# A two-layer AdaLN kernel: where the first attention's clears, plain scores, modulation rows, weight loads and value products stand

## The chip, the cores and the metric

The kernel runs on one core of one Trainium2 chip. The metric is the device time of one execution in microseconds (us); lower is better. The engines are TensorE (PE, with weight loads shown apart as PEld), VectorE (DVE), ScalarE (ACT), GpSimd (POOL) and SyncE (SP), which issues the DMA transfers. Each works through a list of its own in order, and waits on semaphores.

## What is computed

Two layers over x of 8 batches, 256 tokens, 128 features, all in float32. Each layer normalises, scales and shifts by rows that come from a small conditioning vector (AdaLN), adds attention through a gate, and does the same with a feed-forward part. Only the first attention is touched:

```python
q = proj(Wq, bq)
k = proj(Wk, bk)
v = proj(Wv, bv)
scale = 1.0 / np.sqrt(Dh).astype(np.float32)
energy = jnp.einsum('bhsd,bhtd->bhst', q, k) * scale
attn = jax.nn.softmax(energy, axis=-1)
out = jnp.einsum('bhst,bhtd->bhsd', attn, v)
out = out.transpose(0, 2, 1, 3).reshape(B, S, D)
return out @ Wo.T + bo
```

There are 16 heads of 8 features. Behind it come a mixture of experts with a shared part, then the second layer with a block-sparse attention and a quantised feed-forward part.

## The kernel before

**Front.** The tokens go through in four chunks of 512 (two batches each). For each chunk DVE takes the moments (L504 to L518), POOL the inverse root (L475), DVE normalises (`normal`, L523), PE transposes (L595), ACT modulates into `hT` (L643), PE projects queries and keys (L603) and values (L615), ACT copies queries and keys out (`qk_out`, L651) and DVE the values with their bias (`values`, L554). Queries and keys are then spread by DMA, eight transfers of 64 KB for each chunk (`sp_heads`, L409), into `qp` and `kp`, where each head has 32 rows: 8 features, one row for its maximum (in `qp`) or a one (in `kp`), and zeros that clears have put there (L469, L482, L558, L657). `qk_out(c)` for c of 2 and 3 waits until the heads of chunk c - 2 have landed. `v_lo` and `v_hi` hold the values with a column of ones (L476 to L478).

**Modulation rows.** One product (L587), a copy (L661) and small DVE steps (`mod_rows`, L537 to L545) make four rows and an output bias for each batch; they go to HBM (L421) and come back broadcast to 128 rows for all batches at once (`bc` by L425, `h` by L428).

**Groups.** A group is four heads of one batch; a batch has four, in the order GROUPS. "Plain" (nat) scores (L677) are there for the row maxima alone (DVE reduces them, L829); the maxima are transposed (L751), copied by ACT with the sign changed (L882), and sent by SP as one more row into `qp` (`sp_rows`, L416). The transposed scores (L686) then come out with the maximum subtracted; ACT takes the exponential (L891); PE multiplies with the values (`pe_values`, L736). Plain scores run one batch ahead: `pe_scores(group, phase)` issues two fills of transposed scores of this group and two of plain scores of the group four on; each kind has three PSUM banks, so that a fill waits for the third fill before it to have been read. Each float32 product shows as two PE records. Behind a batch's groups come: copy out (L898), transpose (L760), division (`dve_normalise`, L838 and L840), transpose (L768), copy (L903), output product (L775), gate (L850), and POOL's addition to x (L495). All of these, and the maxima, share one PSUM bank (`ps_m`) in the order of MISC.

**SP's order.** SP issues in one list: ones, heads of chunks 0 and 1, modulation rows out, row of maxima (0, 0), heads 2, row (0, 1), heads 3, modulation rows in, the output weights in eight pieces (L402), row (1, 0), and so on with expert weights in between. The weights of what follows are waited for together, when the shared part of the mixture begins.

Of the kernel before, what the change touches and what calls it, by code (L numbers as in the profile page):

```python
# [57 lines left out]
def build(nc, x_in, ct_in, wmod_in, wattn0_in, bcol_in, brow_in, wattn1_in, router_in, wsh_in, wshd_in,  # L58
          wgu_in, wdn_in, ffn_up_in, ffn_down_in, out):
    with ExitStack() as ctx:  # L60
# [73 lines left out]
        modr_t = [prob[i][:, 0:2 * P] for i in range(2)]  # L134
# [63 lines left out]
        s_in = sems("in", "ct wmod wmod1 wmod_rows attn bias brow wo")  # L198
# [150 lines left out]
        V_BANK = [ps_pv, ps_m]  # L349
# [22 lines left out]
        def sp_front_loads(sp):  # L372
# [7 lines left out]
            sp.dma_start(wattn[0][:, 0:3, :], wattn0_in[:, 0:3, :]).then_inc(s_in["attn"], 16)  # L380
# [42 lines left out]
        def sp_mod_rows_in(sp):  # L423
            sp.wait_ge(l0["row_stored"], 16)
            sp.dma_start(bc[:].rearrange("p b k e -> p b (k e)"),  # L425
                         mod_dram[:, 0:4 * P].unsqueeze(0).to_broadcast([P, NB, 4 * P])).then_inc(l0["rows_in"], 16)
# [4 lines left out]
        def sp_attention(sp):
# [1685 lines left out]
```

## Time and profile before

| | us |
|---|---|
| median of 3 runs | 554.91 |
| lowest and highest run | 552.7 and 557.54 |
| profiled execution | 555.19 |
| its span, first to last instruction | 553.4 |

PE is busy 405.2 us of the span, DVE 312.4, ACT 219.1, POOL 119.5; the mean granted clock of PE is 0.850. A row of the timeline gives the start, the duration, engine, line and operation, what it writes and reads, the count, and in brackets the idle time of the engine before it with what ended it. A row of windows gives the stretch, its length, the busy us (and instructions) of PE, PEld, DVE, ACT and POOL in this order, PE's granted clock as a share of full speed, the busy share of the DMA engines and the GB/s they moved. A row of the chain of work that ended last gives start, share on the chain, and what it was.

### The profile page before, as it was taken

What the parts mean: (1) busy time and instruction counts of PE and PEld (TensorE: products, weight loads), DVE (VectorE), ACT (ScalarE), POOL (GpSimd) and SP (SyncE); (2) the same over time, 40 slices, a digit from 0 to 9 for tenths busy, and PEclk for the clock granted to TensorE, in tenths of its full rate; (3) what the DMA queues carried; (4) which work ended last, traced back from release to release, by engine and by line L of the source; (5) the groups of instructions that cost most, each with busy time, mean ns of one, the idle gap of its engine ahead of it and who ended that gap; (6) DMA issues with size and microseconds to landing.
All of it is one profiled execution on the core that took longest, in us unless ns stands there. A gap on an engine that the chain in (4) does not pass through costs nothing.

```text
span 553.4 us, 10823 instructions
## 1 busy us (share of the span) xinstructions
PE 405.2 (73%) x4190; PEld 269.5 (49%) x4191; DVE 312.4 (56%) x622; ACT 219.1 (40%) x411; POOL 119.5 (22%) x132
## 2 busy tenths in 40 slices
PE   4598969999999881897788773605779873666756
PEld 1365545555555540564556663503456652344545
DVE  6965426666666404646334439465357762478881
ACT  5313435555555540332113220503445542568541
POOL 4700030000000004000740007840000113154542
PEclk9975779999999986889799995755779995689995
DMA  5402631110111062000123321100000000000000
GB/s 133 67 12 43 124 113 40 40 41 4 39 41 50 8 223 61 1 0 1 43 74 93 103 68 34 42 1 0 4 2 4 4 4 1 0 1 20 14 16 28
DMA packets 22390, 22.11 MB, mean 40 GB/s; under 512 B 2432, under 2 KB 17280, under 8 KB 22344
## 3 DMA queue, kind: packets, MB, share of 16 engines
q1 hardware_dynamic: 21320, 19.36, 13.5%
q0 software_dynamic: 1024, 2.10, 1.3%
q8 instruction: 33, 0.54, 0.4%
q14 instruction: 13, 0.11, 0.1%
HBM read 12.78 MB, written 6.31 MB: 34 GB/s over the span
## 4 chain that ended last, share of the span: by engine, by line
PE 52%; DVE 18%; ACT 11%; issue 7%; POOL 6%; SPq 4%; DMA 2%; DVEq 1%; ACTq 0%; POOLq 0%
PE ps L686 9%; PE ps L677 6%; PE ps L736 5%; PE ps L1105 5%; POOL arena L1064 4%; PE ps L1250 3%; ACT arena L891 3%; PE ps L1097 2%; PE ps L1419 2%; DVE h L523 2%; SPq L402 2%; POOL lnt L294 2%; DVE arena L1930 1%; DVE arena L1926 1%; PE ps L1433 1%
## 5 line engine op out<-in xcount | busy, mean ns | idle before, releaser
L829 DVE TENSOR_REDUCE arena<-ps 128x2 f32<-128x512 f32 x128 | 83.2, 688 | 57.3 <-PE ps L677 56.5
L686 PE MATMUL ps<-arena 32*128 32x256 f32 x512 | 91.8, 430 | 15.6 <-ACT arena L891 10.1
L891 ACT ACTIVATE arena<-ps 128x512 f32<-128x512 f32 x128 | 69.7, 595 | 65.6 <-PE ps L686 65.5
L677 PE MATMUL ps<-arena 32*128 32x256 f32 x512 | 94.2, 445 | 2.0 <-DVE arena L829 2.0
L686 PEld LDWEIGHTS ps<-arena 32*128 32x128 f32 x512 | 60.5, 200 | 41.4 <-ACT arena L891 23.6
L677 PEld LDWEIGHTS ps<-arena 32*128 32x128 f32 x512 | 60.8, 206 | 7.7 <-DVE arena L829 5.0
L736 PE MATMUL ps<-arena 128*9 128x256 f32 (+1 forms) x512 | 35.6, 397 | 0.0
L1105 PE MATMUL ps<-hT,weights 128*128 128x512 f32 (+1 forms) x64 | 33.4, 659 | 0.0
L495 POOL TENSOR_TENSOR x<-x,arena 128x256 f32<-128x256 f32 x8 | 5.8, 722 | 127.0 <-DVE arena L850 127.0
L1064 POOL DMA_INDIRECT arena<-slot_results,arena x16 | 20.5, 1279 | 54.2 <-DMA slot_results<-arena 49.7
L1778 PE MATMUL ps<-wmod,arena 128*128 128x352 f32 x64 | 24.1, 526 | 4.4 <-ACT arena L1848 3.6
L1056 POOL DMA_INDIRECT slots<-arena x16 | 15.7, 984 | 48.5 <-DVE arena L1043 43.9
L1097 PEld LDWEIGHTS ps<-weights,arena 128*128 128x128 f32 x128 | 17.2, 201 | 16.2 <-issue 12.8
L1097 PE MATMUL ps<-weights,arena 128*128 128x128 f32 x128 | 18.3, 289 | 8.9 <-DVE arena L1146 8.9
L1146 DVE TENSOR_TENSOR arena<-arena,ps 128x512 f32<-128x512 f32 x16 | 11.0, 686 | 24.5 <-ACT arena L1130 24.1
L1130 ACT ACTIVATE arena<-ps 128x512 f32<-128x512 f32 x16 | 9.6, 597 | 36.3 <-PE ps L1105 36.3
L1616 POOL TENSOR_TENSOR x<-x,arena 128x256 f32<-128x256 f32 x8 | 5.8, 724 | 83.6 <-DVE arena L1583 83.6
L1419 PE MATMUL ps<-wattn,h 128*32 128x128 f32 x512 | 19.0, 292 | 6.6 <-ACT arena L1513 3.6
L1798 PE MATMUL ps<-weights,arena 128*128 128x128 f32 (+1 forms) x96 | 15.5, 321 | 10.0 <-ACT arena L1871 10.0
L1250 PE MATMUL ps<-weights,arena 128*128 x64 | 17.9, 402 | 6.2 <-DVE arena L1299 3.1
L1798 PEld LDWEIGHTS ps<-weights,arena 128*128 128x128 f32 (+1 forms) x96 | 13.8, 225 | 12.4 <-ACT arena L1871 12.4
L1778 PEld LDWEIGHTS ps<-wmod,arena 128*128 128x128 f32 x64 | 13.1, 215 | 12.9 <-ACT arena L1848 6.4
(263 smaller groups left out, 764.5 us busy)
## 6 DMA issues: line engine op xcount, KB each, us to landing
arena<-arena SPq DMA_DIRECT2D x34, 64.0 KB
bc<-mod_rows SPq DMA_DIRECT2D x1, 2048.0 KB, 11.0
weights<-in_wgu SPq DMA_DIRECT2D x4, 512.0 KB, 4.0
slots<-zeros SPq DMA_DIRECT2D x8, 256.0 KB, 6.2
arena<-slots SPq DMA_DIRECT2D x16, 128.0 KB, 2.2
slot_results<-arena SPq DMA_DIRECT2D x16, 128.0 KB, 1.8
x<-in_x SPq DMA_DIRECT2D x4, 256.0 KB, 4.9
weights<-in_wdn SPq DMA_DIRECT2D x2, 512.0 KB, 5.4
```

The source lines that it names most:

```text
L677: return pe.matmul(NAT_BANK[(4 * group + j) % 3][:, qt * SEQ:(qt + 1) * SEQ], qp[32 * r_:32 * r_ + 32, b // 2, g, at + qt * P:at + (qt + 1 ...
L686: return pe.matmul(T_BANK[(4 * group + r_) % 3][:, kt * SEQ:(kt + 1) * SEQ], kp[32 * r_:32 * r_ + 32, b // 2, g, at + kt * P:at + (kt + 1) ...
L736: mm = pe.matmul(ps_pv[32 * r_:32 * r_ + wide, hf * SEQ:(hf + 1) * SEQ], v[:, TPB * b + kt, 4 * hf + r_, :], prob[(4 * group + r_) % 8][:, ...
L829: dve.tensor_reduce(by_head[:, :, NAT_ROWS[j], g2], NAT_BANK[fill % 3].rearrange("p (t k) -> p t k", t=TPB), AX_X, ALU.max).then_inc(s["na ...
L891: act.activation(prob[fill % 8], T_BANK[fill % 3], ACT.Exp, scale=SCALE).then_inc(s["exp"], 1)
L1064: pool.indirect_dma_start(gathered[:, t, :], None, y_dram, bass.IndirectOffsetOnAxis(ap=pos_i[:, t:t + 1], axis=0)).then_inc(m["gathered"] ...
L1097: mm = pe.matmul(ps_pv[:, k * P:(k + 1) * P], shT[f][:, k * P:(k + 1) * P], w_shd[:, f, :], start=f == 0 and k == 0, stop=f == FT - 1, ski ...
L1105: mm = pe.matmul(ps_t[f % 2][:, a * 512:(a + 1) * 512], w_sh[:, a, f * P:(f + 1) * P], hT[:, ds(512 * c, 512)], start=True, stop=True)
L1250: mm = pe.matmul(G_BANK[p][:, k, :], slot_T[p][:, k, :], w[k], start=True, stop=True)
L1419: mm = pe.matmul(B_KV[32 * a:32 * a + 32, i * P:(i + 1) * P], h_sel[:, at:at + BLK], wattn[1][:, 2, :], start=True, stop=True)
L1778: mm = pe.matmul(FGU[:, n, a, 0:W1], xT[t % 2][:, n * P:(n + 1) * P], wuT[:, a * W1:(a + 1) * W1], start=True, stop=True)
L1798: mm = pe.matmul(F_Y[:, n, :], aT[t % 2][0:w, n, c, :], wdT[0:w, t, c, :], start=c == 0, stop=c == 2)
```

## The change

The clears of `v_lo`, `v_hi`, `qp` and `kp` on POOL wait until all four chunks are normalised. The plain scores of batch 0 (groups 0 to 3) leave the head of `pe_attention` and stand between the chunks' transposes and projections in `pe_front`, with DVE's reduces between its `values`; the PSUM banks of the front are handed out so that this fits. The modulation-row product, its copy and the DVE steps move to the end of the front, and the attention's groups wait for the copy. The rows come back batch by batch, with the expert weights in smaller pieces; POOL adds the output bias batch by batch. The output weights come in natural order with the other attention weights in one load, and `dve_normalise` writes the heads in that order, in four instructions. `pe_values` runs one key tile of 128 at a time: the first between the two score phases, the second behind them. Constants of semaphores follow. The diff, shortened:

```diff
...
 T_BANK = [ps[:, 3 + i, :] for i in range(3)]
-V_BANK = [ps_pv, ps_m]
+TR_BANK = [ps[:, i, :] for i in (0, 1, 5, 5)]
+QK_BANK = [[ps[:, i, :] for i in pair] for pair in ((2, 3), (4, 5), (3, 4), (3, 4))]
+V_BANK = [ps[:, i, :] for i in (6, 7, 6, 6)]
 GROUPS = (1, 0, 3, 2)
...
     sp.dma_start(wmod[:, 0, 0:2, :], wmod_in[:, 0, 0:2, :]).then_inc(s_in["wmod"], 16)
-    sp.dma_start(wattn[0][:, 0:3, :], wattn0_in[:, 0:3, :]).then_inc(s_in["attn"], 16)
+    sp.dma_start(wattn[0][:], wattn0_in).then_inc(s_in["attn"], 16)
...
-def sp_output_weights(sp):
-
-    for f in range(2):
-        by_head = wattn0_in[64 * f:64 * f + 64, 3, :].rearrange("(j r d) n -> j r d n", j=2, r=4)
-        for r_ in range(4):
-            at = 64 * f + 16 * r_
-            sp.dma_start(wattn[0][at:at + 16, 3, :], by_head[:, r_]).then_inc(s_in["wo"], 16)
...
-def sp_mod_rows_in(sp):
-    sp.wait_ge(l0["row_stored"], 16)
-    sp.dma_start(bc[:].rearrange("p b k e -> p b (k e)"),
-                 mod_dram[:, 0:4 * P].unsqueeze(0).to_broadcast([P, NB, 4 * P])).then_inc(l0["rows_in"], 16)
-    sp.wait_ge(l0["tr"], NCHUNK)
-    sp.dma_start(h[:, 0:NB, :], mod_dram[:, 4 * P:5 * P].unsqueeze(0).to_broadcast([P, NB, P]))\
-      .then_inc(l0["rows_in"], 16)
+def sp_mod_rows_in(sp, b):
+
+    if b == 0:
+        sp.wait_ge(l0["row_stored"], 16)
+        sp.wait_ge(l0["tr"], NCHUNK)
+    for dst, k in ((bc[:, b].rearrange("p k e -> p (k e)"), slice(0, 4 * P)), (h[:, b, :], slice(4 * P, 5 * P))):
+        sp.dma_start(dst, mod_dram[b, k].unsqueeze(0).to_broadcast([P, k.stop - k.start])).then_inc(l0["rows_in"][b % 2], 16)
...
     sp_heads(sp, 1)
-    sp_mod_rows_out(sp)
     sp_rows(sp, 0, 0)
...
             sp_heads(sp, 3)
-            sp_mod_rows_in(sp)
-            sp_output_weights(sp)
-        if 1 <= b < 5:
-            e = slice(4 * b - 4, 4 * b)
+            sp_mod_rows_out(sp)
+        if b >= 1:
+            sp_mod_rows_in(sp, b - 1)
+            e = slice(2 * b - 2, 2 * b)
             sp.dma_start(w_gu[:, e, :], wgu_in[:, e, :]).then_inc(moe["weights"], 16)
-        elif b == 5:
-            sp.dma_start(w_sh, wsh_in).then_inc(moe["weights"], 16)
-            sp.dma_start(w_router, router_in).then_inc(moe["weights"], 16)
-        elif b == 6:
-            sp.dma_start(w_shd, wshd_in).then_inc(moe["weights"], 16)
-            sp.dma_start(wmod[:, 1], wmod_in[:, 1]).then_inc(s_in["wmod1"], 16)
         if b + 1 < NB:
             sp_rows(sp, b + 1, 0)
+        if b == 4:
+            sp.dma_start(w_router, router_in).then_inc(moe["weights"], 16)
+            sp.dma_start(w_shd, wshd_in).then_inc(moe["weights"], 16)
+        elif 5 <= b < 7:
+            f = slice(256 * (b - 5), 256 * (b - 4))
+            sp.dma_start(w_sh[:, :, f], wsh_in[:, :, f]).then_inc(moe["weights"], 16)
+    sp_mod_rows_in(sp, NB - 1)
+    sp.dma_start(w_gu[:, 14:16, :], wgu_in[:, 14:16, :]).then_inc(moe["weights"], 16)
+    sp.dma_start(wmod[:, 1], wmod_in[:, 1]).then_inc(s_in["wmod1"], 16)
     for n in range(2):
...
-WEIGHT_LOADS = 9
+WEIGHT_LOADS = 14
...
         pool.tensor_tensor(lnt[:, 7, ts], lnt[:, 6, ts], half[:, ts], op=ALU.pow).then_inc(s["root"], 1)
+    pool.wait_ge(s["xn"], NT)
     pool.memset(v_lo[:, :, :, DH:DH + 1], 1.0).then_inc(s["v_one"], 1)
...
     s = l0
-    pool.wait_ge(s["rows_in"], 32)
-    pool.wait_ge(s["xn"], NT)
     for b in range(NB):
+        pool.wait_ge(s["rows_in"][b % 2], 32 * (b // 2 + 1))
         xs = x[:, TPB * b:TPB * (b + 1), :]
         pool.tensor_tensor(xs, xs, h[:, b:b + 1, :].to_broadcast([P, TPB, P]), op=ALU.add).then_inc(s["biased"], 1)
-    pool.wait_ge(s["biased"], NB)
-    for b in range(NB):
+        pool.wait_ge(s["biased"], b + 1)
         pool.wait_ge(s["misc_read"], MISC["wo", b, 0] + 1)
-        xs = x[:, TPB * b:TPB * (b + 1), :]
         pool.tensor_tensor(xs, xs, y_att[b % 2], op=ALU.add).then_inc(s["y_added"], 1)
...
     values(1)
-    mod_rows()
+    dve_max(dve, 0)
+    dve_max(dve, 1)
     values(2)
+    dve_max(dve, 2)
+    dve_max(dve, 3)
     values(3)
+    mod_rows()
...
         pe.wait_ge(s_in["wmod_rows"], 16)
+        pe.wait_ge(s["v_sb"], NCHUNK)
...
         pe.wait_ge(s["xn"], 4 * c + 4)
-        if c >= 2:
-            pe.wait_ge(s["hT"], 2 * c - 2)
+        if c == 2:
+            pe.wait_ge(s["qk_sb"], 4)
+        if c == 3:
+            pe.wait_ge(s["hT"], 6)
         for t in range(4):
-            tr = pe.transpose(ps_nat[c % 2][:, t * P:(t + 1) * P], h[:, 4 * c + t, :], ident[:])
+            tr = pe.transpose(TR_BANK[c][:, t * P:(t + 1) * P], h[:, 4 * c + t, :], ident[:])
...
         if c >= 2:
-            pe.wait_ge(s["qk_sb"], 2 * c - 2)
+            pe.wait_ge(s["qk_sb"], 2 * c)
         for side in range(2):
-            pe.matmul(ps[:, 2 + 2 * (c % 2) + side, :], wattn[0][:, side, :], hT[:, 512 * c:512 * (c + 1)],
+            pe.matmul(QK_BANK[c][side], wattn[0][:, side, :], hT[:, 512 * c:512 * (c + 1)],
...
     def project_v(c):
-        if c == 0:
-            pe.wait_ge(s["row_copy"], 1)
         if c == 1:
...
         if c >= 2:
-            pe.wait_ge(s["v_sb"], c - 1)
+            pe.wait_ge(s["v_sb"], (1, 3)[c - 2])
         for t in range(4):
             at = 512 * c + t * P
-            mm = pe.matmul(V_BANK[c % 2][:, t * P:(t + 1) * P], hT[:, at:at + P], wattn[0][:, 2, :],
+            mm = pe.matmul(V_BANK[c][:, t * P:(t + 1) * P], hT[:, at:at + P], wattn[0][:, 2, :],
...
     transposed(0)
-    mod_rows()
     pe.wait_ge(s_in["attn"], 16)
...
     project_qk(1)
-    transposed(2)
     project_v(1)
+    transposed(2)
     project_qk(2)
+    pe_scores(pe, 0 - 4, 0)
+    pe_scores(pe, 0 - 4, 1)
     transposed(3)
     project_v(2)
+    pe_scores(pe, 1 - 4, 0)
+    pe_scores(pe, 1 - 4, 1)
+    pe_scores(pe, 2 - 4, 0)
+    pe.wait_ge(s["v_sb"], 2)
+    pe_max_T(pe, 0, 0)
+    pe_scores(pe, 2 - 4, 1)
     project_qk(3)
+    pe_scores(pe, 3 - 4, 0)
     project_v(3)
+    pe_scores(pe, 3 - 4, 1)
+    mod_rows()
...
     modulate(0)
-    act.wait_ge(mod[0]["col_mm"], 2)
-    act.activation(modr[0:NB, 0:4 * P], ps_pv[0:NB, :], ACT.Copy).then_inc(s["row_copy"], 1)
...
     modulate(3)
+    act_max_out(act, 0, 0)
     qk_out(3)
+    act.wait_ge(mod[0]["col_mm"], 2)
+    act.activation(modr[0:NB, 0:4 * P], ps_pv[0:NB, :], ACT.Copy).then_inc(s["row_copy"], 1)
...
-def pe_values(pe, group):
+def pe_values(pe, group, kt):
     s = l0
...
     hf, jj = divmod(GROUPS[gi], 2)
-    if gi == 0 and b:
+    if gi == 0 and b and kt == 0:
         pe.wait_ge(s["o_read"], b)
     v, wide = (v_hi, 17 + DH) if jj else (v_lo, DH + 1)
-    for kt in range(TPB):
-        for r_ in range(4):
-            if kt == 0:
-                pe.wait_ge(s["exp"], 4 * group + r_ + 1)
-            mm = pe.matmul(ps_pv[32 * r_:32 * r_ + wide, hf * SEQ:(hf + 1) * SEQ],
-                           v[:, TPB * b + kt, 4 * hf + r_, :], prob[(4 * group + r_) % 8][:, kt * SEQ:(kt + 1) * SEQ],
-                           start=jj == 1 and kt == 0, stop=jj == 0 and kt == 1, skip_group_check=True)
-    mm.then_inc(s["pv"], 1)
+    for r_ in range(4):
+        if kt == 0:
+            pe.wait_ge(s["exp"], 4 * group + r_ + 1)
+        mm = pe.matmul(ps_pv[32 * r_:32 * r_ + wide, hf * SEQ:(hf + 1) * SEQ],
+                       v[:, TPB * b + kt, 4 * hf + r_, :], prob[(4 * group + r_) % 8][:, kt * SEQ:(kt + 1) * SEQ],
+                       start=jj == 1 and kt == 0, stop=jj == 0 and kt == 1, skip_group_check=True)
+    if kt == 1:
+        mm.then_inc(s["pv"], 1)
...
     pe.wait_ge(s["hT"], 2 * NCHUNK)
-    pe.wait_ge(s["qk_sb"], 2 * NCHUNK - 3)
-    for gi in range(4):
-        pe_scores(pe, gi - 4, 0)
-        if gi == 2:
-            pe.wait_ge(s["v_sb"], NCHUNK)
-            pe_max_T(pe, 0, 0)
-        pe_scores(pe, gi - 4, 1)
...
     pe.wait_ge(s["v_one"], 3)
+    pe.wait_ge(s["row_copy"], 1)
     for b in range(NB):
...
             pe_scores(pe, group, 0)
+            if group:
+                pe_values(pe, group - 1, 0)
             pe_scores(pe, group, 1)
...
             if group:
-                pe_values(pe, group - 1)
+                pe_values(pe, group - 1, 1)
             if gi == 2 and b + 1 < NB:
...
             if b and gi == 3:
-                if b == 1:
-                    pe.wait_ge(s_in["wo"], 16 * 8)
                 pe_out(pe, b - 1)
-    pe_values(pe, 4 * NB - 1)
+    pe_values(pe, 4 * NB - 1, 0)
+    pe_values(pe, 4 * NB - 1, 1)
...
     dve.wait_ge(s["den"], b + 1)
-    dve.tensor_tensor(o_nat.rearrange("p t (n c) -> p t n c", c=DH), m[:, :, :, 0:DH],
-                      dn.unsqueeze(3).to_broadcast([P, TPB, H, DH]), ALU.mult).then_inc(s["misc_read"], 1)
+    out_by = o_nat.rearrange("p t (f j r d) -> p t f j r d", f=2, j=2, r=4)
+    by_row = m.rearrange("p t (f r j) c -> p t f j r c", f=2, j=2)
+    dn_by = dn.rearrange("p t (f r j) -> p t f j r", f=2, j=2)
+    for f in range(2):
+        for j in range(2):
+            ins = dve.tensor_tensor(out_by[:, :, f, j], by_row[:, :, f, j, :, 0:DH],
+                                    dn_by[:, :, f, j].unsqueeze(3).to_broadcast([P, TPB, 4, DH]), ALU.mult)
+    ins.then_inc(s["misc_read"], 1)
...
     dve.wait_ge(s["misc_mm"], MISC["wo", b, 0] + 1)
-    if b == 0:
-        dve.wait_ge(s["rows_in"], 32)
...
 def dve_attention(dve):
-    for gi in range(4):
...
     act.wait_ge(s["pv"], 4 * b + 4)
+    if b == 0:
+        act.wait_ge(s["row_done"], 7)
...
```

## Rows read from the trace of the kernel before

**Rows 1.** Windows by stage: us, busy by engine (instructions), PE clock, DMA share, GB/s.

```profile
0.00:17.30 17.30, 9.34 (x30) 4.82 (x32) 12.61 (x63) 9.64 (x12) 8.12 (x17) 1.00 0.48 121
17.30:26.70 9.40, 3.60 (x18) 1.99 (x16) 9.40 (x6) 3.00 (x6) 8.68 (x5) 0.92 0.53 63
...
38.70:47.70 9.00, 8.22 (x36) 4.90 (x34) 5.32 (x9) 0.37 (x1) 0.00 (x0) 0.51 0.10 18
47.70:62.40 14.70, 13.52 (x96) 8.46 (x96) 7.05 (x11) 6.14 (x10) 0.00 (x0) 0.50 0.37 58
...
70.70:76.10 5.40, 0.03 (x1) 0.04 (x1) 0.00 (x0) 0.00 (x0) 1.72 (x3) 0.71 0.58 175
...
80.80:190.70 109.90, 103.50 (x1225) 63.70 (x1226) 69.11 (x124) 61.01 (x121) 4.33 (x6) 1.00 0.11 32
```

**Rows 2.** Timeline, 16 to 25 us, normalisation, clears and the copy of queries and keys.

```profile
16.51 0.88 DVE L554 TENSOR_TENSOR arena<-ps,brow 128x128 f32<-128x128 f32 x4
...
17.04 1.95 POOL L478 MEMSET arena<- 128x2048 f32 x1
17.30 9.33 DVE L523 TENSOR_SCALAR h<-x,lnt 128x128 f32<-128x128 f32 x4
...
18.95 7.03 POOL L482 MEMSET arena<- 128x2048 f32 x4
...
24.05 1.26 ACT L651 ACTIVATE arena<-ps,bcol 128x512 f32<-128x512 f32 x2 [4.84 <-DMA arena<-arena]
```

**Rows 3.** Timeline, the modulation-row product.

```profile
9.12 1.88 PE L587 MATMUL ps<-wmod,sc 128*8 128x512 f32 x2
```

**Rows 4.** Timeline of DVE, reduces of plain scores, a pair a row.

```profile
37.50 1.29 DVE L829 TENSOR_REDUCE arena<-ps 128x2 f32<-128x512 f32 x2 [0.21 <-PE ps L677]
...
39.00 1.53 DVE L829 TENSOR_REDUCE arena<-ps 128x2 f32<-128x512 f32 x2 [0.21 <-PE ps L677]
...
41.01 1.53 DVE L829 TENSOR_REDUCE arena<-ps 128x2 f32<-128x512 f32 x2 [0.49 <-PE ps L677]
```

**Rows 5.** Timeline, the first two groups with transposed scores.

```profile
48.16 0.63 PE L686 MATMUL ps<-arena 32*128 32x256 f32 x1
...
50.47 1.28 ACT L891 ACT_TABLE_LOAD   x1 [7.73 <-PE ps L686]
...
59.84 1.92 PE L736 MATMUL ps<-arena 128*25 128x256 f32 x16
...
61.69 0.79 PE L686 MATMUL ps<-arena 32*128 32x256 f32 x1
```

**Rows 6.** SP's issues on the timeline, then the chain that ended last.

```profile
44.14 6.66 SPq L409 DMA_DIRECT2D arena<-arena  x8
...
62.84 5.91 SPq L402
...
73.33 2.69 DMA arena<-arena
```

**Rows 7.** Chain that ended last, one group of the steady part.

```profile
105.20 0.20 PE ps L686
...
105.86 0.61 ACT arena L891
...
108.22 0.98 PE ps L736 x16
```

**Rows 8.** Timeline of the same group.

```profile
105.98 1.29 DVE L829 TENSOR_REDUCE arena<-ps 128x2 f32<-128x512 f32 x2 [1.11 <-PE ps L677]
...
106.72 0.48 PE L677 MATMUL ps<-arena 32*128 32x256 f32 x1
```

**Rows 9.** Chain, the first and last of 25 runs of values, four a batch.

```profile
80.84 0.98 PE ps L736 x16
...
190.75 0.98 PE ps L736 x16
```

**Rows 10.** Page, costliest groups: busy us, mean ns, idle before.

```profile
L686 PEld LDWEIGHTS ps<-arena 32*128 32x128 f32 x512 | 60.5, 200 | 41.4 <-ACT arena L891 23.6
```

More of the change, by code:

```diff
@@ L133, in build @@
         ones_t = r.take(512)
-        modr_t = [prob[i][:, 0:2 * P] for i in range(2)]
+        modr_t = [o_sb[:, 2 * P * i:2 * P * (i + 1)] for i in range(2)]
         STACKS_AT, STACKS_END = 7168, 15360
@@ L196, in sems @@
             return {**named, **{n + "0": start.get(n, 0) for n in named}}
-        s_in = sems("in", "ct wmod wmod1 wmod_rows attn bias brow wo")
+        s_in = sems("in", "ct wmod wmod1 wmod_rows attn bias brow")
         s_x = [sem(f"in_x{c}") for c in range(NCHUNK)]
@@ L339, in build @@
         moe["gathered"] = [sem(f"moe_gathered{p}") for p in range(2)]
-        l0 = sems("l0", "stat fold root xn tr hT ones v_one zero qk_mm qk_sb v_mm v_sb nat_mm nat_read "
-                  "t_mm exp pv o_read misc_mm misc_read den y_added biased row_copy row_done row_stored "
-                  "rows_in")
+        l0 = sems("l0", "stat fold root xn tr hT v_one zero qk_mm qk_sb v_mm v_sb nat_mm nat_read "
+                  "t_mm exp pv o_read misc_mm misc_read den y_added biased row_copy row_done row_stored")
+        l0["rows_in"] = [sem(f"l0_rows_in{p}") for p in range(2)]
         l0["loaded"] = [sem(f"l0_loaded{c}") for c in range(NCHUNK)]
@@ L390, in sp_ones @@
             if n == 0:
-                sp.wait_ge(s["ones"], 1)
+                sp.wait_ge(s_id, 3)
             sp.wait_ge(s["zero"], 4 * n + 4)
@@ L421, in sp_mod_rows_out @@
             sp.dma_start(mod_dram, modr[0:NB, :]).then_inc(l0["row_stored"], 16)
-        def sp_mod_rows_in(sp):
-            sp.wait_ge(l0["row_stored"], 16)
-            sp.dma_start(bc[:].rearrange("p b k e -> p b (k e)"),
-                         mod_dram[:, 0:4 * P].unsqueeze(0).to_broadcast([P, NB, 4 * P])).then_inc(l0["rows_in"], 16)
-            sp.wait_ge(l0["tr"], NCHUNK)
-            sp.dma_start(h[:, 0:NB, :], mod_dram[:, 4 * P:5 * P].unsqueeze(0).to_broadcast([P, NB, P]))\
-              .then_inc(l0["rows_in"], 16)
+        def sp_mod_rows_in(sp, b):
[3 more added lines that the diff above has]
+            for dst, k in ((bc[:, b].rearrange("p k e -> p (k e)"), slice(0, 4 * P)), (h[:, b, :], slice(4 * P, 5 * P))):
+                sp.dma_start(dst, mod_dram[b, k].unsqueeze(0).to_broadcast([P, k.stop - k.start]))                  .then_inc(l0["rows_in"][b % 2], 16)
         def sp_attention(sp):
@@ L469, in pool_front @@
             pool.memset(qp[:, 0], 0.0).then_inc(s["zero"], 1)
-            pool.memset(ones_t, 1.0).then_inc(s["ones"], 1)
+            pool.memset(ones_t, 1.0).then_inc(s_id, 1)
             pool.wait_ge(s_half, 1)
@@ L548, in values @@
                 dve.wait_ge(s["v_mm"], c + 1)
-                src = V_BANK[c % 2].rearrange("p (t f j r d) -> p t f j r d", t=4, f=2, j=2, r=4)
+                src = V_BANK[c].rearrange("p (t f j r d) -> p t f j r d", t=4, f=2, j=2, r=4)
                 bias = brow[:, 0, :].rearrange("p (f j r d) -> p f j r d", f=2, j=2, r=4)
@@ L570, in dve_front @@
             values(1)
+            dve_max(dve, 0)
+            dve_max(dve, 1)
+            values(2)
+            dve_max(dve, 2)
+            dve_max(dve, 3)
+            values(3)
             mod_rows()
-            values(2)
-            values(3)
         def pe_front(pe):
@@ L627, in pe_front @@
             project_qk(1)
+            project_v(1)
             transposed(2)
-            project_v(1)
             project_qk(2)
+            pe_scores(pe, 0 - 4, 0)
+            pe_scores(pe, 0 - 4, 1)
             transposed(3)
             project_v(2)
+            pe_scores(pe, 1 - 4, 0)
[4 more added lines that the diff above has]
+            pe_scores(pe, 2 - 4, 1)
             project_qk(3)
+            pe_scores(pe, 3 - 4, 0)
             project_v(3)
+            pe_scores(pe, 3 - 4, 1)
+            mod_rows()
         def act_front(act):
@@ L642, in modulate @@
                     b = 2 * c + q
-                    act.activation(hT[:, b * SEQ:(b + 1) * SEQ], ps_nat[c % 2][:, q * SEQ:(q + 1) * SEQ], ACT.Identity,
+                    act.activation(hT[:, b * SEQ:(b + 1) * SEQ], TR_BANK[c][:, q * SEQ:(q + 1) * SEQ], ACT.Identity,
                                    bias=modc[:, 0, SA, b:b + 1], scale=modc[:, 0, CA, b:b + 1]).then_inc(s["hT"], 1)
@@ L650, in qk_out @@
                     act.wait_ge(s["qk_mm"], 2 * c + side + 1)
-                    act.activation(qk_c[side][c % 2], ps[:, 2 + 2 * (c % 2) + side, :], ACT.Identity,
+                    act.activation(qk_c[side][c % 2], QK_BANK[c][side], ACT.Identity,
                                    bias=bcol[:, side:side + 1]).then_inc(s["qk_sb"], 1)
@@ L845, in dve_gate @@
             dve.wait_ge(s["misc_mm"], MISC["wo", b, 0] + 1)
-            if b == 0:
-                dve.wait_ge(s["rows_in"], 32)
+            dve.wait_ge(s["rows_in"][b % 2], 32 * (b // 2 + 1))
             if b >= 2:
@@ L858, in dve_attention @@
         def dve_attention(dve):
-            for gi in range(4):
-                dve_max(dve, gi)
             for b in range(NB):
@@ L906, in act_attention @@
             s = l0
-            act_max_out(act, 0, 0)
-            act.wait_ge(s["row_stored"], 16)
             for b in range(NB):
```

## The prediction

> **What bounds the kernel now.** I read the windows by stage first [rows 1], then the timeline of each stage that looked loose, then the chain of work that ended last. The reader is to see five stretches in [rows 1]. From 17.3 to 26.7 us TensorE (PE) does 3.6 us of work in 9.4 while VectorE (DVE) and GpSimd (POOL) are both "full". Then it runs plain scores, from 38.7 to 47.7 at a granted clock of 0.51 (1.2 of the 2.4 GHz). From 47.7 to 62.4 the first two groups of the attention run at 0.50. From 70.7 to 76.1 PE does nothing. From 80.8 to 190.7, 110 us, the batches repeat with PE busy 103.5 us at clock 1.00. Behind the attention's tail nothing is touched by the change; the weights whose loads it reorders are first needed there, and the last of those loads is issued a whole batch earlier.
>
> Three causes stand behind this. (a) At 17.30 DVE starts the last four normalisations (L523), which take 9.33 us, while POOL clears v_hi (L478, 1.95 us) and four 128x2048 blocks (L482, 7.03 us) [rows 2]: they end when the clears end. The `values` work (L554), which reads PSUM, ran beside the clears in 0.88 us for four. (b) The wait of 5.4 us at 70.7: PE needs the row of maxima that SP sends at 73.33, and SP was issuing eight loads of the output weights from 62.84, the first of them 5.91 us long, behind the 2 MB of modulation rows [rows 6]. (c) In each group of the steady part PE runs two score phases and a run of 16 value passes. Between the phases it waits for the exponential of the first fill (0.61 us on the chain) and for DVE's reduce of the same fill: DVE starts at 105.98, PE's next plain score at 106.72 [rows 7, 8]. The chain leaves the first phase at 105.86, so 0.86 us lie between.
>
> **The change, part by part.** The sum goes by four stretches: until the first transposed score (48.16 before [rows 5]); from there to the end of the values run in batch 1's first group (80.84 + 0.98 = 81.82); six batches to 190.75 + 0.98 = 191.73; the rest [rows 9].
>
> *1. Start to first transposed score.* The clears move behind the normalisations. Of L523's 9.33 us the clears that still ran from 17.30 on make 8.7; that leaves 0.6, call it 1 us, so DVE is free near 18.5 instead of 26.6. That isn't worth 8 us: ScalarE (ACT) held the next stage at 24.05, having waited 4.84 us for the DMA that spreads the first heads [rows 2], and the first plain scores need the same DMA. It is issued some 0.5 us earlier (an estimate under the 1.88 us of the modulation-row product, L587, that leaves the head of PE's queue [rows 3]); 64 KB more of weights at the 121 GB/s of the first 17 us give 0.5 back to x's chunks, off this path [rows 1]. So plain scores begin at 23.5. From there: at full clock a pair of fills goes every 1.50 us (37.50 to 39.00), at half clock every 2.01 us (39.00 to 41.01) [rows 4]. Four groups are eight pairs, 12 to 16 us. Interleaved PE work (a transpose, two value projections, one query/key projection) is bounded by the 3.60 us of like work that PE did in 17.3 to 26.7 at clock 0.92 and twice that at half clock [rows 1], the lower one less what hides beside DVE: 3 to 7. Then a new chain that PE waits for, since `row_copy` now stands ahead of the attention: last pair reduced (1.29), `values` (0.88), L587 (1.88), the copy to SBUF (under 0.9, a reduce's size), 4 to 5 us [rows 2 to 4]. Sum 23.5 + 12 + 3 + 4 = 42.5 at best, 23.5 + 16 + 7 + 5 = 51.5 at worst. I take 45.5: mixed clock, nearer to the best since dense projections now stand between the groups. Gain 2.7 us (-3.3 to +5.7).
>
> *2. First five groups, 33.66 us.* Two groups at half clock, 48.16 to 61.69: 13.53. The idle 5.40. Group 4, from the row's landing at 76.02 to 81.82: 5.80, partly at half clock because of that idle. Groups 2 and 3, the remaining 8.93. The eight output-weight loads are gone (one load at the start carries them, and the normalisation writes natural head order instead), the modulation rows go by batch, so SP sends the row of maxima when ACT has made it. The eight head loads of the last chunk still stand ahead of it, 6.66 us for eight [rows 6], begun two groups earlier: done in time. Idle becomes 0. The split values take half of the 1.92 us run at half clock into group 1's wait: 13.53 to 12.6. Groups 2 and 3: 8.4. Group 4 at full clock: a quarter of a steady batch, 18.32 / 4 = 4.58 [rows 9], less 0.4, 4.2. New 25.2, gain 8.5. Bounds: if group 0 and 1 already run at full clock, 4.2 each plus the 1.28 of ACT's table load [rows 5], 3 more; if the idle stays half, 4 less.
>
> *3. Six batches, 109.9 us.* A run of 16 passes takes 0.98; four passes side by side go every 0.20 us (105.20's piece) [rows 7], so eight take 0.98 - 0.40 = 0.58. The first half goes into the 0.86 us in which PE waits anyway; the second stays behind phase 1. Off the path: 0.98 - 0.58 = 0.40 per group, 24 groups: 9.6 us. What is late next: the nat score of fill 3 still waits for DVE, so phase 1 ends where it did. Queued behind the new first half on PE is phase 1 itself; the half itself waits for the last exponential of the group before, a whole phase old by then, so nothing. Bounds: if phase 1 shifts by the whole 0.58, a loss of 0.18 per group, 4 us; if the wait swallowed all 0.61 of exponential, 14.6.
>
> Here a rule speaks against the change. The trace shows score weight loads at 200 ns each, off PE's path within a phase [rows 10]. The Trainium skill, "TensorE: Matmul & The Clock Gate", Part 3, says that a weight load overlaps running matmuls only where their row groups differ; values use all 128 rows, so each of the added changes between scores and values would show a load. By it the gain would be 0.20 per group, 4.8 us here, not 9.6. The row's own 0.18 us of start per run is what I take.
>
> *4. The rest.* Three groups of the last batch, 1.2 us. The normalisation becomes four instructions; four L554 take 0.88 [rows 2], so the tail's one costs less than 0.5 more. Gain 0.8. POOL adds one bias per batch where it added eight at once, while it waits for DVE; nothing. The weights in fourteen pieces arrive under the same cover.
>
> Sum: 2.7 + 8.5 + 9.6 + 0.8 = 21.6. The profiled execution took 555.2 us (span 553.4), 0.3 above the median of the runs, 554.9: 555.2 - 21.6 = 533.6.
>
> **The rivals.**
> *A. Full clock throughout the start.* Dense projections between the plain scores keep 1.00 as the denser 80.8 to 190.7 does. Then stretch 1 ends near 43 (2.5 more) and the two first groups give 3 to 4 more: 527 to 528. Against it: plain scores alone stood at 0.51 from 38.7, and PE idles in the new `row_copy` chain.
> *B. The split pays for its weight loads,* as a mechanism of this kernel: 0.20 us more per group over 29 groups, 5.8: 539. For it: 200 ns loads, 32 rows against 128. Against it: the 16-pass run follows the scores on the chain without a gap.
> *C. The start stays at half clock,* stretch 1 ends near 50: 533.6 + 4.5 + some 2 of groups at half clock, 540. For it: the clock of 0.50 from 38.7 to 62.4.
> *D. Slower.* The per-batch loads (256 KB rows, 64 KB bias, 256 KB weights) stand ahead of each batch's second row of maxima in SP's queue. At 175 GB/s they take 3.3 us, at 63 GB/s, the slowest of [rows 1], 9.1; half a batch, 8.4 us, passes before that row is issued, and its landing of 2.69 us fits one group of 4 with 1.3 to spare. It turns the sign at 21.6 / 7 = 3.1 us of stall per batch, loads of 12.8 us, 45 GB/s: lower than any of these stretches.
> *E. No effect:* stretch 1 loses 3.3, stretch 3 loses 4 and half of the idle stays: 555.2 - (-3.3 + 4.5 - 4 + 0.8) = 557; the three misses would have to meet.
>
> **How the numbers follow.** Forecast 0.50, with a range of its own from 529 to 538; A 0.17, B 0.14, C 0.11, D 0.04, E 0.04. A down to 523 with A's groups at their best, B and C together up to 546: 523 to 546 leaves out D, E and the far ends. Faster by over 1% (about what a measurement of this kernel tells from no change) takes the forecast, A, B and C: 0.92; same 0.04; slower 0.04.
>
> **What would show it.** Right: L523's last four at about 1 us; no idle near 70; the head DMA still the gate at 23 to 24 us; the first transposed score between 43 and 50; values runs of eight passes, the first half inside the wait; a batch of 16.7 us instead of 18.3. Wrong: a batch near 17.5 (B), or over 18.3 with PE waiting for the rows of maxima (D); PE idle over 6 us ahead of the first transposed score; clears that hold `values` or the reduces.

## The result, and the profile after

The kernel after took 537.54 us (median of 4 runs, 535.48 to 541.9), the kernel before beside it 556.22: ratio 0.968, 95% interval 0.959 to 0.977. That is 3.9 us over the forecast and inside the range. Here and below, a run more than 1.5% above the fastest of its kernel is left out of the ratios. The profiled execution, 541.9 us, was the slowest of the four; its terms are set against the 555.2 of the profile before. Windows by stage, after:

```profile
17.30:24.50 7.20, 4.02 (x19) 2.10 (x17) 1.50 (x7) 2.14 (x5) 6.53 (x6) 1.00 0.54 64
24.50:45.30 20.80, 19.25 (x68) 11.13 (x70) 8.66 (x16) 3.38 (x7) 2.83 (x2) 0.51 0.19 28
52.50:61.80 9.30, 9.23 (x66) 5.79 (x70) 5.47 (x12) 4.86 (x8) 0.00 (x0) 0.50 0.05 15
61.80:74.70 12.90, 12.90 (x176) 7.02 (x168) 8.90 (x14) 7.97 (x16) 0.00 (x0) 0.99 0.28 36
74.70:176.00 101.30, 99.93 (x1224) 57.15 (x1222) 69.73 (x141) 60.62 (x121) 8.71 (x12) 1.00 0.16 45
459.60:540.00 80.40, 53.80 (x244) 38.01 (x244) 49.89 (x75) 40.38 (x76) 32.39 (x30) 0.82 0.05 14
```

Against [rows 1] the idle stretch near 70 is gone and the six steady batches take 101.3 instead of 110 us. But the granted clock stands at 0.51 (the lower of the two levels, 1.2 GHz) from 24.5 to 45.3, through all plain scores but the last few, and at 0.50 for the first groups. It fell behind a stretch in which PE had little to do, the wait for the first heads (windows, after):

```profile
22.00:24.00 2.00, 0.43 (x2) 0.00 (x0) 0.00 (x0) 0.00 (x0) 2.00 (x3) 1.00 0.53 66
24.00:26.00 2.00, 1.50 (x10) 1.21 (x10) 0.00 (x0) 1.27 (x2) 2.00 (x2) 0.64 0.54 67
```

In the timeline of the front (after), the first lines answer to [rows 2]:

```profile
16.81 1.11 DVE L517 TENSOR_SCALAR h<-x,lnt 128x128 f32<-128x128 f32 x4
18.38 1.96 POOL L475 MEMSET arena<- 128x2048 f32 x1
18.77 0.88 DVE L548 TENSOR_TENSOR arena<-ps,brow 128x128 f32<-128x128 f32 x4 [0.85 <-PE ps L614]
20.28 7.04 POOL L479 MEMSET arena<- 128x2048 f32 x4
24.48 1.27 ACT L660 ACTIVATE arena<-ps,bcol 128x512 f32<-128x512 f32 x2 [4.08 <-DMA arena<-arena]
24.50 2.05 PE L687 MATMUL ps<-arena 32*128 32x256 f32 x10 [2.06 <-DMA arena<-arena]
```

The normalisation costs 1.11 us where it cost 9.33, a clear (L475) runs beside the values (L548) without holding them, and ACT and PE both wait for the heads' DMA until 24.5. The chain of work that ended last, from the end of the front to the steady part (after; start, duration, engine, work):

```profile
48.48 1.27 DVE arena L834 x2
49.75 0.80 DVE arena L548 x4
50.55 0.14 issue
50.68 1.03 PE ps L586 x2
...
51.74 0.60 ACT arena L679
52.33 0.24 issue
52.57 0.76 PE ps L696
...
62.69 0.56 PE ps L745 x8
...
70.21 0.56 PE ps L745 x8
...
74.16 0.55 PE ps L745 x8
...
91.08 0.55 PE ps L745 x8
...
92.70 0.56 PE ps L745 x8
...
108.00 0.55 PE ps L745 x8
...
175.45 0.55 PE ps L745 x8
```

The first transposed score (L696) starts at 52.57, against 48.16 in [rows 5]. Where [rows 7] have one value run of 0.98 us, the chain has two of 0.55 to 0.56 for each group, and a batch is 91.08 to 108.00, 16.92 us.

| Term | forecast gain | measured gain | from |
|---|---|---|---|
| to the first transposed score | 2.7 | -4.4 | 48.16, 52.57 |
| first five groups | 8.5 | 11.5 | 33.66, 22.14 |
| six batches | 9.6 | 8.6 | 109.9, 101.3 |
| the rest | 0.8 | -2.4 | see below |
| sum | 21.6 | 13.3 | 555.2 - 541.9 |

The rest: the last batch gains 2.9 (15.8 to 12.9 us, at clock 0.90 before and 1.00 now), its tail loses 1.0, and the stages that the change does not touch lose 4.4 (to rounding). Of that, 3.8 are the last feed-forward stage: 80.4 us at clock 0.82, where before had 76.6 at 0.86. A second profile of the same kernel (e5, 535.1 us) has the values of before, so that loss belongs to one execution. By that profile the four gains are -2.1, 11.7, 8.6 and 1.9, together 20.1. Its last stage:

```profile
456.40:533.00 76.60, 51.28 (x244) 36.91 (x244) 50.34 (x75) 40.34 (x75) 32.31 (x30) 0.86 0.05 14
```

### The profile page after: what moved, and what is told of

Same layout as the page of the kernel before. It is cut to its first block, busy times and chain, and to the rows that moved or that the text cites. A ratio compares the mean times of both kernels' runs of the same rounds, so it can differ in the third digit from the quotient of the medians.

```text
span 540.2 us, 10866 instructions
## 1 busy us (share of the span) xinstructions
PE 403.4 (75%) x4190; PEld 261.3 (48%) x4191; DVE 305.2 (56%) x646; ACT 218.6 (40%) x411; POOL 119.9 (22%) x132
## 4 chain that ended last, share of the span: by engine, by line
PE 59%; DVE 14%; issue 8%; ACT 8%; POOL 6%; DMA 3%; SPq 1%; DVEq 1%; ACTq 0%; POOLq 0%
PE ps L696 12%; PE ps L745 6%; PE ps L687 6%; PE ps L1113 5%; POOL arena L1072 4%; PE ps L1258 3%; PE ps L1427 2%; PE ps L1105 2%; PE ps L1786 2%; PE ps L1806 2%; POOL lnt L294 2%; PE ps L1441 1%; DMA arena<-arena 1%; ACT arena L1521 1%; PE ps L1277 1%
## 5 line engine op out<-in xcount | busy, mean ns | idle before, releaser
L687 PE MATMUL ps<-arena 32*128 32x256 f32 x512 | 91.2, 441 | 3.6 <-DMA arena<-arena 2.1
L696 PE MATMUL ps<-arena 32*128 32x256 f32 x512 | 81.9, 415 | 0.9 <-ACT arena L679 0.9
L696 PEld LDWEIGHTS ps<-arena 32*128 32x128 f32 x512 | 53.6, 192 | 26.9 <-issue 19.2
L687 PEld LDWEIGHTS ps<-arena 32*128 32x128 f32 x512 | 57.9, 204 | 10.2 <-DVE arena L834 4.1
L745 PE MATMUL ps<-arena 128*9 128x256 f32 (+1 forms) x512 | 40.3, 388 | 0.0
L1786 PE MATMUL ps<-wmod,arena 128*128 128x352 f32 x64 | 25.7, 553 | 4.3 <-ACT arena L1856 3.5
L486 POOL TENSOR_TENSOR x<-x,h 128x256 f32<-128x256 f32 x8 | 5.8, 727 | 97.0 <-DMA h<-mod_rows 97.0
L1064 POOL DMA_INDIRECT slots<-arena x16 | 15.8, 987 | 48.7 <-DVE arena L1051 44.1
L1154 DVE TENSOR_TENSOR arena<-arena,ps 128x512 f32<-128x512 f32 x16 | 11.0, 687 | 24.5 <-ACT arena L1138 24.1
L1624 POOL TENSOR_TENSOR x<-x,arena 128x256 f32<-128x256 f32 x8 | 5.8, 726 | 84.5 <-DVE arena L1591 84.5
L1806 PEld LDWEIGHTS ps<-weights,arena 128*128 128x128 f32 (+1 forms) x96 | 13.8, 225 | 13.3 <-ACT arena L1879 13.3
L1786 PEld LDWEIGHTS ps<-wmod,arena 128*128 128x128 f32 x64 | 13.7, 225 | 13.3 <-ACT arena L1856 6.5
```

The source lines that it names most:

```text
L687: return pe.matmul(NAT_BANK[(4 * group + j) % 3][:, qt * SEQ:(qt + 1) * SEQ], qp[32 * r_:32 * r_ + 32, b // 2, g, at + qt * P:at + (qt + 1 ...
L696: return pe.matmul(T_BANK[(4 * group + r_) % 3][:, kt * SEQ:(kt + 1) * SEQ], kp[32 * r_:32 * r_ + 32, b // 2, g, at + kt * P:at + (kt + 1) ...
L745: mm = pe.matmul(ps_pv[32 * r_:32 * r_ + wide, hf * SEQ:(hf + 1) * SEQ], v[:, TPB * b + kt, 4 * hf + r_, :], prob[(4 * group + r_) % 8][:, ...
L1786: mm = pe.matmul(FGU[:, n, a, 0:W1], xT[t % 2][:, n * P:(n + 1) * P], wuT[:, a * W1:(a + 1) * W1], start=True, stop=True)
L1806: mm = pe.matmul(F_Y[:, n, :], aT[t % 2][0:w, n, c, :], wdT[0:w, t, c, :], start=c == 0, stop=c == 2)
```

## The experiments

Two things were to be told apart. One: which part brings the gain. Two: why stretch 1 lost instead of gaining. Theory: the front's granted clock fell. Rivals: the row product and its copy at its end cost it, or the heads' DMA does.

**e1_clears: only the clears move,** in the kernel before.

```diff
+            pool.wait_ge(s["xn"], NT)
             pool.memset(v_lo[:, :, :, DH:DH + 1], 1.0).then_inc(s["v_one"], 1)
```

> The kernel before, with one line added: POOL waits for all sixteen normalised tiles ahead of the clears of v_lo, v_hi, qp and kp. Theory 1 (the heads' DMA is the next gate, at 24 us): the last four normalisations take about 1 us, the first plain score comes near 25 us instead of 33.4, and the first transposed score near 40 instead of 48; the time is some 8 us shorter, 547. Rival (the gate and a lower granted clock behind it give the 8 us back): plain scores begin near 25 at half clock, the first transposed score comes at 46 to 48, and the time is 553 to 556.

Measured: 555.37 us, ratio 0.995 (0.991 to 1.000). First transposed score at 47.90 against 48.16: this and the time lie in the rival's ranges, though the first plain score came at 32.05 and not near 25. Chain of the front, then two windows (e1):

```profile
18.11 6.27 DMA arena<-arena
24.40 1.26 ACT arena L652 x2
25.66 0.92 ACT hT L644 x2
26.63 3.78 PE ps L604 x4
...
24.00:26.00 2.00, 0.00 (x0) 0.00 (x0) 1.86 (x4) 1.60 (x3) 2.00 (x2) 0.84 0.53 66
26.00:28.00 2.00, 1.37 (x2) 0.84 (x3) 0.97 (x5) 0.57 (x2) 2.00 (x2) 0.50 0.54 68
```

DVE's eight free microseconds end at the heads' landing, 24.40; ACT's queue then puts the copy out of queries and keys ahead of the next chunk's modulation, and the projections behind it run at half clock (3.78 us for four; after shows such a set of four at 20.45 in 1.99). The clock fell here while PE stood idle, 6 us ahead of any plain score.

**e2_split: only the value products split by key tile.**

```diff
+                    if group:
+                        pe_values(pe, group - 1, 0)
...
-                        pe_values(pe, group - 1)
+                        pe_values(pe, group - 1, 1)
```

> The kernel before, with the value products split by key tile and nothing else. Theory 1 (half a run of values lies inside PE's wait for the first exponential and reduce): 0.40 us for each of 29 groups, 11.6, a batch of 16.7 us, time 543 to 545. Rival (the added changes between scores and values show a weight load each): 0.20 us a group, a batch of 17.5, time 549. Rival (phase 1 shifts by the half run): a batch of 18.3 to 19, time 555 or more.

Measured: 543.85 us, 0.977 (0.973 to 0.981), 12.2 us less than the 556.0 beside it. The split is the larger part of the gain. The wait near 70 is still there (windows, e2):

```profile
66.50:72.50 6.00, 0.07 (x4) 0.00 (x0) 0.56 (x1) 0.32 (x1) 0.00 (x0) 0.77 1.04 352
```

**e3_loads: only SP's loads** (rows by batch, no separate output weights, natural head order in the normalisation).

```diff
-                    sp_mod_rows_in(sp)
-                    sp_output_weights(sp)
+                if b >= 1:
+                    sp_mod_rows_in(sp, b - 1)
```

> The kernel before, with the load order of the changed one alone: output weights in the first attention load, heads in natural order behind the division, modulation rows and expert weights batch by batch, POOL's bias batch by batch. Theory 1 (SP's queue made the idle of 70.7 to 76.1): no idle there, no clock loss behind it, 7 us shorter, 548. Rival (the row of maxima then waits behind the heads of the last chunk or the per-batch loads): idle of 3 us or more ahead of some group, time 552 or more.

Measured: 549.59 us, 0.986 (0.980 to 0.992), 6.4 less. The chain shows no gap near 70; group ends follow each other (e3):

```profile
68.86 0.99 PE ps L728 x16
73.25 0.98 PE ps L728 x16
77.82 0.99 PE ps L728 x16
```

**e4_three: the edits of e1, e2 and e3 together;** the plain scores and the row product stay where they were.

```diff
+            pool.wait_ge(s["xn"], NT)
...
+                        pe_values(pe, group - 1, 0)
...
+                sp_mod_rows_in(sp, b - 1)
```

> The three edits of the runs beside it together; plain scores stay at the head of the attention and the modulation rows stay early in the front, so this is the changed kernel without the moves inside the front. Theory 1 (the moves inside the front cost time: in the changed kernel's profile the first transposed score comes at 52.6 us, against 48.2 before): first transposed score near 40, time 526 to 531, less than the changed kernel's 537.5. Rival (the moves inside the front are worth something, and the profiled 52.6 us is a bad draw of the clock): time 538 or more.

Measured: 535.88 us, 0.964 (0.959 to 0.970). By medians the parts are 0.6 + 12.2 + 6.4 = 19.2 us against 20.1 together, by the ratios 0.5 + 2.3 + 1.4 = 4.2% against 3.6%: within their intervals they add. The first transposed score comes at 47.41, not near 40. The kernel after, beside other runs of before, stood at 0.968 and 0.971, intervals overlapping: moving the plain scores and the row product into the front shows no gain. In e4 a row of maxima stands in SP's list behind the heads of the last chunk; it is 3.31 us on the chain, but PE stood idle for only 0.22 of these (chain, then timeline, e4):

```profile
62.35 0.38 ACT arena L881
62.75 3.31 DMA arena<-arena
66.10 0.48 PE L679 MATMUL ps<-arena 32*128 32x256 f32 x1 [0.22 <-DMA arena<-arena]
```

**e5_again: the kernel after once more.** No edit.

> The changed kernel itself once more, for a second draw of the clock in its front and beside the next three. Theory 1 (plain scores between the chunks leave PE idle ahead of the heads' landing, so the granted clock falls in every execution): clock 0.50 from about 25 to 45 us again, first transposed score at 51 to 53 us, time 536 to 540. Rival (the first profile was a bad draw): clock 1.00 over most of that stretch, first transposed score at 43 to 47 us.

Measured: 536.48 us, 0.971 (0.962 to 0.980). First transposed score at 50.24: stretch 1 loses 2.1 here, 4.4 in the first profile. The clock falls to 0.50 in both, but here not for the whole stretch: its mean is 0.66, where the first profile has 0.51 (windows, e5):

```profile
24.60:44.50 19.90, 18.14 (x79) 10.85 (x80) 9.06 (x17) 4.02 (x7) 3.12 (x2) 0.66 0.23 34
```

**e6_rows_mid: the row product leaves the end of the front.** It goes into the bank of the small products, ahead of group 2's scores.

```diff
+            mod_rows()
+            pe_scores(pe, 2 - 4, 0)
+            pe.wait_ge(s["row_copy"], 1)
...
-            mod_rows()
```

> The changed kernel with the modulation-row product and its copy taken off the end of the front: the product goes into the other value bank ahead of group 2's plain scores, the copy runs on ScalarE ahead of the first row of maxima. Theory 1 (the chain values, product, copy stands on PE's path for some 4 us, 48.5 to 52.6): first transposed score 3 to 4 us earlier, time 533 to 535. Rival (the groups would then wait for the reduces and the heads anyway): first transposed score within 1 us of the changed kernel's, same time.

Measured: 536.06 us, 0.963 (0.952 to 0.974). The first transposed score comes at 47.98, 2.3 earlier than in e5, but DVE's row steps (50.2 to 51.9) then delay the reduces of group 4, and the first five groups take 23.7 us against 22.0 in e5. By time this is inconclusive: the interval holds the ratios of after, too.

**e7_filler: the front with PE kept busy.** Fourteen products of 512 columns that nothing reads, in the waits of `pe_front`, and one wait for the modulated chunk ahead of the bank's reuse.

```diff
+                    pe.matmul(ps[:, 5, :], wattn[0][:, 0, :], hT[:, 0:512], start=True, stop=True)
...
+            filler(4)
             pe_scores(pe, 0 - 4, 0)
```

> The changed kernel with 14 more products on PE whose result nobody reads, in a bank that is free then: four while PE waits for the first heads, one behind each phase of plain scores up to group 2, four ahead of the modulation-row product and one behind it. Theory 1 (PE's idle time lets the granted clock fall, and the front's 20 us at half clock are what the forecast missed): clock 1.00 from 24 us on, first transposed score at 43 to 46 us, the two first groups faster too, time 526 to 531. Rival (the clock falls all the same, or the front is bound by DVE and DMA): first transposed score at 51 us or later, time 538 or more.

Measured: 535.96 us, 0.966 (0.958 to 0.973), the first transposed score at 50.21. The clock stood at 1.00 throughout, but the products are too long for the waits, and up to there the two effects cancel. The first five groups take 19.9 us against 22.0 in e5, although PE stands idle for 1.17 us until a row of maxima lands. That gain does not show in the total: in this execution the stages behind the six batches, which the edit does not touch, took 2.4 us longer than in e5 (chain, then timeline, e7):

```profile
22.88 3.43 PE ps L620 x8
27.37 1.06 PE ps L620 x2
61.72 4.26 DMA arena<-arena
66.02 0.48 PE L709 MATMUL ps<-arena 32*128 32x256 f32 x1 [1.17 <-DMA arena<-arena]
```

**e8_heads_order: four loads of the heads in the order 0, 2, 1, 3.**

```diff
-                for r_ in range(4):
+                for r_ in (0, 2, 1, 3):
```

> The changed kernel with the four row blocks of each head spread issued in the order 0, 2, 1, 3 instead of 0, 1, 2, 3. In the profiles the spread moves 65 to 67 GB/s for 16 us and its first half lands at 24.4 us. Theory 1 (two neighbouring transfers go to the same few partitions' side and share its rate; blocks 0 and 2 lie 64 partitions apart): the first half lands 2 us or more earlier, plain scores begin at 22.5 or before, the time falls by 2 us or more. Rival (SP's issue, 0.70 us each, or the source side sets the rate): landing within 0.5 us of 24.4, same time.

Measured: 533.92 us, 0.966 (0.958 to 0.974): in time not to be told from after. The heads land 1.4 us earlier, at 23.1 (less than the 2 us of theory 1), and the first transposed score comes at 47.64 (chain, e8; in after that transfer takes 6.22 us from 18.23):

```profile
18.06 5.04 DMA arena<-arena
23.14 1.18 PE ps L687 x10
47.64 0.76 PE ps L696
```

**e9_three_order: e4 with that order.** The edit is the two diffs above.

> The kernel with the three edits (late clears, split values, load order) and plain scores behind the front, with the heads spread in the order 0, 2, 1, 3. Theory 1 (the landing of the heads gates either front, and in this one the last chunk's heads also hold the row of maxima of batch 1 for 3.3 us): plain scores begin 1.5 to 3 us earlier, that wait shrinks by 1 to 3 us, time 529 to 532. Rival (the granted clock falls one stretch earlier and takes it back): 534 or more.

Measured: 534.03 us, 0.959 (0.955 to 0.962). PE waits for no row of maxima, the heads land at 23.2 where e4 had 24.0, the clock still falls, and the first transposed score is at 45.77. The time is the rival's (534 or more).

**e10_rows_order: after, with e8's order and e6's row product,** DVE's row steps now between the reduces of groups 2 and 3.

```diff
             dve_max(dve, 2)
+            mod_rows()
             dve_max(dve, 3)
```

> The changed kernel with the heads spread in the order 0, 2, 1, 3 and the modulation-row product, its copy and DVE's row steps among the plain scores. Theory 1 (landing and row chain are separate pieces of PE's path): 1.4 us plus 2 to 4 us off the front, first transposed score at 44 to 46 us, no late reduces of group 4 behind the row steps, time 529 to 532. Rival (what the front saves is spent at half clock in the first groups): time 534 or more.

Measured: 528.62 us, 0.947 (0.941 to 0.952), four runs from 524.4 to 529.7 and one of 540.0. First transposed score at 43.93; the clock fell for a shorter time (windows, e10):

```profile
23.10:44.00 20.90, 19.34 (x96) 11.05 (x98) 11.37 (x24) 5.88 (x9) 3.89 (x3) 0.76 0.23 43
```

**e11_light_filler: e10 with nine unread products of 256 columns.**

```diff
+                    pe.matmul(ps[:, 5, 0:256], wattn[0][:, 0, :], hT[:, 0:256], start=True, stop=True)
...
+            filler(2)
             pe_scores(pe, 0 - 4, 0)
```

> The kernel beside it with nine products of 256 columns on PE that nobody reads, half as long as before: two ahead of the first plain scores, one behind each of five phases and beside the rest. Theory 1 (the clock stays at 1.00 and the products fit into the 0.7 us that PE waits for DVE in each phase): first transposed score at 40 to 43 us, first two groups at full clock, time 523 to 528. Rival (too little work to hold the clock, or the products lengthen the phases): first transposed score at 45 us or later, time within 2 us of the kernel beside it.

Measured: 523.52 us, 0.940 (0.936 to 0.943), runs from 522.4 to 524.1: the best version, ahead of both kernels. First transposed score at 41.07 (windows, e11):

```profile
23.60:41.00 17.40, 17.40 (x105) 10.86 (x106) 11.37 (x24) 5.40 (x9) 4.56 (x3) 1.00 0.19 31
41.00:52.80 11.80, 11.35 (x136) 6.41 (x130) 9.32 (x18) 6.60 (x13) 0.00 (x0) 1.00 0.33 67
```

**e12_light_alone: after with fourteen such products and no other move.** The edit is e7's, with 256 columns and the same added wait. This is the run that comes nearest to changing the clock alone: order, banks and loads are those of after, and all that is added is work for PE.

> The changed kernel with the 14 unread products of the earlier run cut from 512 to 256 columns, and nothing else: the heads' order and the modulation rows stay as the change has them. Theory 1 (what the forecast missed in the front is the granted clock alone, some 7 us between the first transposed score at 50.2 to 52.6 and the 45.5 of the forecast; the long products gave it back by their own length): clock 1.00 throughout, first transposed score at 43 to 46 us, time 527 to 531. Rival (the row chain and the heads' landing hold the front whatever the clock): first transposed score at 48 us or later, time 534 or more.

Measured: 530.40 us, 0.954 (0.948 to 0.959). Windows, chain and timeline (e12):

```profile
24.50:45.50 21.00, 20.40 (x116) 12.68 (x116) 12.08 (x25) 4.91 (x9) 3.26 (x2) 1.00 0.31 44
25.66 0.63 PE ps L620 x2
57.05 4.24 DMA arena<-arena
61.34 0.48 PE L709 MATMUL ps<-arena 32*128 32x256 f32 x1 [1.15 <-DMA arena<-arena]
```

At clock 1.00 the first transposed score starts at 45.44, with the heads landing at 24.5 as in after. PE does more work than after and ends stretch 1 sooner, by 7.1 us than in the first profile of after and by 4.8 than in e5. A product (two instructions) takes 0.63 us on the chain where e7's takes 1.06. All five runs (527.4 to 531.7) lie below all eight of after (535.0 to 542.9). The row of maxima of batch 1 is 4.24 us on the chain behind the last chunk's heads, but PE stands idle for only 1.15 of these, and the first five groups take 19.9 us against 22.1 and 22.0 in the two profiles of after.

## Why the prediction was right in sum and wrong in one step

- **Stretch 1 is the step that failed.** The chain at its end was sized rightly: 1.27 + 0.80 + 1.03 + 0.60 with the issue between them is 4.1 us, against 4 to 5. The gate was named rightly (24.5 against 23.5). What failed is the choice between "12 to 16 us" of scores with "3 to 7" of other work: the prediction took a mixed clock, since projections now stand between the groups. The clock stood at 0.51 from 24.5 to 45.3; the scores with their waits took 15.9 us and the other work 8.0, together 24 (24.5 to 48.5), past the 23 of the two upper ends. Rival C, at 0.11, is what happened there. e12 shows the cause: with the clock held at 1.00 the stretch ends at 45.44, though fourteen products more stand in it. That this is also the forecast's 45.5 is chance, since the forecast had a mixed clock and no such products.
- **Stretch 2 gave 11.5 instead of 8.5.** The idle went, as forecast (e3 alone shows it). The surplus is in the groups: the first two took 10.7 us (52.57 to 63.26) against 12.6, groups 2 and 3 took 7.5 against 8.4, and group 4 took 3.94 against 4.2. The clock came back at 61.8, inside group 1.
- **Stretch 3 was right.** Eight passes take 0.56 us against the 0.58 worked out, a batch 16.92 against 16.7. The six batches gave 8.6 us against 9.6. The shortfall is no more than a small new wait, which the prediction put at nothing: PE's transposition of the maxima (L761) for ACT's copy (L913), 1.4 us over the six batches. e2, which has the split alone, takes the same 101.3 us for them with the same wait (after):

```profile
116.93 0.38 PE L761 MATMUL ps<-ident,arena 128*8 128x128 f32 x2 [0.23 <-ACT arena L913]
```

- **Rival B fell.** Two runs of 0.56 are 1.12 against 0.98 for the whole, so the added start costs 0.14 us per group, where the prediction took 0.18, and e2's 12.2 us confirm it in time. By the rule in "TensorE: Matmul & The Clock Gate", Part 3, of the Trainium skill, as the prediction applied it, batches would have come near 17.5; the trace does not show that.
- **Rivals D and E fell.** In the six batches PE waits for nothing but L913, so the loads by batch delay no row of maxima. D's bounds misread [rows 1]: 63 GB/s is not its slowest row (18, 32 and 58 stand there), and these rates are what was moved, not what the loads could have reached.
- **The rest** came out lower by one execution's clock in an untouched stage, and by the tail: of its 1.0 us the normalisation is 0.2 (four instructions take 0.62 us where one took 0.42), and the last output product 0.5 (L785, 1.22 where it took 0.71).
- **The sum came nearer than its terms.** In the first profile stretch 1 missed by 7.1 us, stretch 3 by 1.0 and the rest by 3.2, and stretch 2 gave 3.0 more than forecast; the sum missed by 8.3. In e5 the misses are 4.8 and 1.0 one way, 3.2 and 1.1 the other, and the sum misses by 1.5. That the total was near is in part luck.
- **Not settled:** what the two moves inside the front are worth. In time e4 without them and after with them differ by less than either interval, and e9 stands between after and e10; in the profiles the first transposed score comes at 47.41 in e4, and at 52.57 and 50.24 in after, so at this clock they may cost. With the clock held they belong to the best version, but they were not taken out of it. What lets the clock fall was not isolated either. In after, e1 and before it first fell during a wait of PE or right behind it (2.1, 3.4 and 5.4 us), in e1 and before with no plain score run yet; in after it then stayed at half from 28 to 44 us, where PE was busy 15.2 of 16. The unread products filled the wait and stood among the plain scores at once. The other order of the loads may help: e8, with nothing else changed, and e10 both have a mean of 0.76 from 23.1 to 44.0, but two executions of after already differ, 0.51 and 0.66.

## What to carry to other kernels

Price a move of work also by the clock that TensorE will be granted in the new order: here that term, with a gate 1.0 us later than forecast, turned a gain of 2.7 us into a loss of 2.1 to 4.4, while PE looked busy. A long in-order run whose inputs are half ready early can be split into an existing wait, and the price read from the chain held: 0.56 us per half against 0.58, and 0.36 off the path per group against 0.40. When a wait is removed, look at what stands ahead of the next consumer in the queue, and read what it costs from the engine's idle time: the row of maxima behind the last heads was 3.31, 4.26 and 4.24 us on the chain in e4, e7 and e12, but PE stood idle for it for 0.22, 1.17 and 1.15.

## What was not expected of the hardware

- PE busy 19.25 of 20.80 us, mostly with plain scores of 32 rows, was granted 0.51; with unread products of 128 rows and 256 columns ahead of them and between them (e12) 20.40 of 21.00 were granted 1.00. Products that nothing reads made the kernel faster by 6 to 7 us in e12 against the two sets of runs of after, and by 5 in e11 against e10; in the profiles 2.9 lie ahead of the first transposed score (43.93 and 41.07).
- The order of four loads, each to its own block of 32 partitions, moved their landing: 24.0 to 24.6 us in the profiles of after, e1, e4, e5, e6 and e12, and 23.1 to 23.2 in e8, e9 and e10. The Trainium skill, "SBUF — State Buffer", section "Door 1: The DMA port swizzle", says that partitions 32 apart reach the same ports and those 64 apart others. That could account for it, but the traces show the landing, not the ports, so the cause stays open.
- POOL's clears beside DVE cost the normalisation 9.33 against 1.11 us and the values nothing (0.88 both times).
